# A weight load moved behind a store, and two gathers that index by columns of the slot table

### What is the reference?

```python
# L0_attn_ref: h = mamba2(rmsnorm(x)) + x, then moe(rmsnorm(h)), h + x_moe
def moe(x, gate_w, w1, w2):
    xf = x.reshape(T, D_MODEL)                       # T = 1024, D_MODEL = 256
    logits = xf @ gate_w.T                           # 8 experts
    vals, idx = lax.top_k(logits, TOP_K)             # TOP_K = 2
    wts = jax.nn.softmax(vals, axis=-1)
    combine = jnp.sum(jax.nn.one_hot(idx, NUM_EXPERTS) * wts[..., None], axis=1)
    h = silu(jnp.einsum('td,efd->tef', xf, w1))      # w1: 8 x 1024 x 256
    eo = jnp.einsum('tef,edf->ted', h, w2)           # w2: 8 x 256 x 1024
    out = jnp.einsum('ted,te->td', eo, combine)
# L0_ffn_ref: layernorm(relu(x @ up)**2 @ down + (x @ expert) * sum of top-2 gate logits)
```

### Which lines change?

The load of expert 7's W2 is issued behind the store of the last batch's `xf` instead of ahead of it, and its two waits go (the wait for `xf` stands ahead of it now). The gathers of tiles 0 and 1 index by columns 0 and 1 of `slot` itself instead of by copies of them in `idx_in`; the later gathers go on copying. The count of GpSimd's chain is two lower from there on.

```diff
                     for e in (3, 4, 5):
                         late(e)
-                    sp.wait_ge(s["ssq_ps"], BATCH)
-                    sp.wait_ge(s["o_ps"], BATCH)
-                    late(7)
                 if not last:
                     decay_rows(b + 1, False)
                     store_base(b)
                 sp.wait_ge(s["xf_ready"], HALF * (b + 1))
                 sp.dma_start(xf_s[at, :].rearrange("(a p) d -> p a d", p=P), xf[:]).then_inc(s["xf_stored"], 16)
                 if last:
+                    late(7)
                     sp.wait_ge(s["dn_ps"], HALF * BATCH)
                     late(6)
                     store_base(b)
@@
-            def fetch(par):
+            def fetch(par, at):
                 gp.indirect_dma_start(xg[par], None, xf_s,
-                                      bass.IndirectOffsetOnAxis(ap=idx_in[par][:, :].bitcast(U32), axis=0))\
+                                      bass.IndirectOffsetOnAxis(ap=at.bitcast(U32), axis=0))\
                     .then_inc(gathered[par], 16)
@@
                 copy_idx(chain, idx_in[par], t)
                 chain.settle_alone()
-                fetch(par)
+                fetch(par, idx_in[par][:, :])
@@
-            for par in range(2):
-                copy_idx(chain, idx_in[par], par)
-            chain.settle_alone()
-            for par in range(2):
-                fetch(par)
+            for t in range(2):
+                fetch(t, slot[:, t:t + 1])
@@
-            done += 1
+            done -= 1
```

### What does the profiler show before the change?

The page is one execution under the profiler, slowest core; times in us unless marked ns, Lnnn a source line. Parts: engine busy times, 40 slices in busy tenths (PEclk is TensorE's granted clock), DMA queues, the critical chain, the costliest instruction groups (busy, mean ns, idle before and its releaser), DMA issues.

```text
span 342.6 us, 6305 instructions
## 1 busy us (share of the span) xinstructions
PE 300.9 (88%) x1684; PEld 255.0 (74%) x1685; DVE 249.4 (73%) x500; ACT 182.5 (53%) x303; POOL 134.4 (39%) x194
## 2 busy tenths in 40 slices
PE   1999989998999989898643999999999999999970
PEld 1887678786887768667432878988899888988860
DVE  3287878576858579596794588888887888788860
ACT  1765444832845544821123665577656776577710
POOL 5430155204621165220126125656454454545431
PEclk9999999999999999999866799999999999999995
DMA  7934997500050001407955011321312122221311
GB/s 245 362 133 186 417 407 272 167 32 0 1 215 0 33 0 72 145 31 251 350 167 165 18 49 31 49 46 31 46 31 44 33 36 40 44 33 31 46 31 15
DMA packets 22654, 36.86 MB, mean 108 GB/s; under 512 B 1760, under 2 KB 17680, under 8 KB 22640
## 3 DMA queue, kind: packets, MB, share of 16 engines
q1 hardware_dynamic: 18656, 31.05, 25.9%
q0 software_dynamic: 3984, 5.64, 9.7%
HBM read 31.64 MB, written 5.04 MB: 107 GB/s over the span
## 4 chain that ended last, share of the span: by engine, by line
PE 40%; DVE 5%; DMA 4%; SPq 3%; issue 2%; POOL 1%; ACT 1%; DVEq 0%; ACTq 0%; POOLq 0%
PE bank L796 16%; PE bank L1094 9%; PE bank L1103 8%; PE bank L1084 4%; SPq L364 3%; DMA xf_s<-xf 3%; PE bank L1060 1%; DMA xn<-xf_s,idx_in 1%; DVE w2s L1271 1%; DVE w2s L1281 1%; DVE w2s L1286 1%; POOL out L551 0%; DVE w2s L1328 0%; DVE w_lo L1470 0%; DVE w_lo L1477 0%
## 5 line engine op out<-in xcount | busy, mean ns | idle before, releaser
L796 PE MATMUL bank<-xhT,dense 128*128 128x256 f32 x272 | 62.8, 387 | 0.0
L796 PEld LDWEIGHTS bank<-xhT,dense 128*128 128x128 f32 x272 | 52.3, 195 | 7.5
L1470 DVE TENSOR_TENSOR w_lo<-w1s,w_hi 128x1024 fp32r<-128x1024 f32 x42 | 49.5, 1220 | 4.2 <-issue 2.5
L739 ACT CAST w_hi<-w1s 128x1024 fp32r x42 | 42.0, 1049 | 10.0 <-DVE tile_ei L1453 9.4
L752 ACT CAST w_hi<-w2s 128x1024 fp32r x20 | 20.9, 1047 | 43.8 <-PE bank L1103 43.6
L551 POOL DMA_INDIRECT out<-xf,idx_out x19 | 31.5, 1655 | 31.6 <-DVE xf L1532 28.2
L1094 PE MATMUL bank<-w2s,xres_h1T 128*128 x160 | 38.0, 380 | 0.9 <-DVE xres_h1T L1485 0.9
L796 PE MATMUL bank<-w_hi,xT_hi 128*128 128x512 f32 x80 | 34.3, 428 | 1.7 <-DVE xT_lo L1461 1.6
L898 PE MATMUL bank<-dense,w2s 128*128 128x256 f32 x128 | 35.5, 417 | 0.0
L533 POOL DMA_INDIRECT xn<-xf_s,idx_in x23 | 26.0, 1129 | 19.3 <-POOL idx_in L530 13.0
L796 PE MATMUL bank<-w_hi,xT_lo 128*128 128x512 f32 x80 | 32.5, 406 | 0.0
(11 more groups left out here) (206 smaller groups left out, 587.0 us busy)
## 6 DMA issues: line engine op xcount, KB each, us to landing
w1s<-in_w1T SPq DMA_DIRECT2D x8, 1024.0 KB, 15.1
w2s<-in_w2T SPq DMA_DIRECT2D x8, 1024.0 KB, 11.7
dense<-da_s SPq DMA_DIRECT2D x8, 512.0 KB, 4.1
w2s<-q_s SPq DMA_DIRECT2D x4, 512.0 KB, 4.0
dense<-in_in_projT SPq DMA_DIRECT2D x1, 1160.0 KB, 6.1
dense<-in_up SPq DMA_DIRECT2D x1, 1024.0 KB, 8.2
dense<-in_down SPq DMA_DIRECT2D x1, 1024.0 KB, 11.2
out<-sh SPq DMA_DIRECT2D x4, 256.0 KB, 3.3
```

Of the source, the lines that this page charges most:

```text
L739: act.copy(w1_hi[:, par:par + 1, k], w1s[:, bass.ds(e, 1), k]).then_inc(s["w1_hi_ready"], 1)
L796: ins = pe.matmul(out_, l, r, start=(n == 0), stop=(n == len(pairs) - 1))
L1470: ve.tensor_tensor(w1_lo[:, par:par + 1, k], w1s[:, bass.ds(e, 1), k], w1_hi[:, par:par + 1, k].bitcast(F32), ALU.subtract).then_inc(s["w1 ...
```

### How long did it take before?

| | before |
|---|---|
| time, median of 3 runs | 344.57 us (344.16 to 345.37) |
| profiled execution, its time | 344.77 us |
| profiled execution, its span | 342.6 us |
| TensorE busy | 300.9 us (88%) |
| VectorE busy | 249.4 us (73%) |
| ScalarE busy | 182.5 us (53%) |
| GpSimd busy | 134.4 us (39%) |
| DMA moved | 36.86 MB, mean 108 GB/s |

### Faster or slower?

The kernel now needs 1.3% less time.

| | before | after |
|---|---|---|
| time, median of 4 runs each, side by side | 344.93 us (344.16 to 345.37) | 340.08 us (339.51 to 341.11) |
| ratio of times | | 0.9865, 95% interval 0.9833 to 0.9897 |
| profiled execution, time and span | 344.77 and 342.6 us | 339.86 and 337.9 us |
| TensorE busy | 300.9 us (88%) | 299.9 us (89%) |
| GpSimd busy | 134.4 us (39%) | 135.9 us (40%) |

The three runs of the kernel before that are named above the change gave 344.57 us; 344.93 has one more. The change makes the kernel 1.35% faster, about 4.7 us. The busy times hardly change (TensorE 1.0 us less, GpSimd 1.5 us more); a wait got shorter. SyncE's queue in the timeline of the kernel after (start us, us, what) shows the new order: five W2, the store, two W2.

A forecast was written before the change was run, and what follows sets the result against it. The tensor engine waits for the first gather, held by a store queued behind a megabyte. Starting the gather 3.3 us earlier, with loads even and a small possible extra, takes 344.6 us to 341.0 us, range 339.4 to 342.7.

The forecast's parts named there:

- one megabyte ahead of a store in SyncE's queue: Store of the expert input: data complete at 167.69 us, held by the megabyte ahead at 348 GB/s, landing at 177.73.
- The store's landing: Without the seventh W2 ahead of it, the store lands about 3.0 us earlier, near 174.7 us.
- the new last condition: Before the first gather: the slot table, written only at 176.23 us, becomes what the gather waits for last.
- The gather's start: First gather starts near 176.3 us instead of 179.57, 3.3 us earlier, which should reach the kernel's end.
- the copies and their settling: Two index copies between store and first gather go away with their settling, 1.8 us, as gathers read the table.
- The gather's length: First gather still takes 4.83 us from start to landing, so it would land at 181.1 us.
- both loads as even: Seventh W2 now ends about when the gather starts, eighth meets it less; the two are taken as even.
- quieter queues: Small extra gain if the first gather meets less traffic: up to 1 us, until the split weights bind.
- The stated way to no gain: Seventh W2 shares DMA engines with the gathers; first takes 3.3 us longer, time 344.6 us; within 0.3% chance 0.09.
- the floor: First expert's product: the rest of its weights is split by 181.18 us, about when the gather would land, 181.1.
- TensorE's low clock might end earlier: Possible small extra gain at the tensor engine, with no amount of its own given.

### Why was the prediction right?

The forecast was 341.0 us (339.4 to 342.7); the measured time is 340.08. The direction and its main cause were right, and two terms of the sum were mis-sized in opposite directions.

**The cause: one megabyte ahead of a store in SyncE's queue.** The prediction said that the store of the experts' input, whose data was complete at 167.69 us but which landed at 177.73, was held by the seventh W2 (expert 7's, 1 MB) ahead of it, and that the first gather and everything behind it hung on that. It was so. With the order of these two transfers alone changed, and the index copies kept, the kernel took 340.84 us beside 344.26 (ratio 0.9885, 0.9855 to 0.9914), and the stretch from the issue of the first W2 that is loaded late (expert 1's) to the first expert product fell from 31.26 to 26.93 us; the whole change brings it to 26.71. The order makes 4.33 of the 4.55 us. The shares don't add up, though: direct indexing alone, with the store left behind the seventh W2, already gave ratios of 0.9908 and 0.9941 in two runs. Either edit alone brings the first gather forward; the order does it reliably and direct indexing does not, as told below. The Trainium skill, "DMA: Bandwidth & Descriptors", section "Queues, rings and completion order", says that an engine takes the descriptors of one ring in their order. The trace agrees: the store landed after 7.3 us instead of 9.4 with a megabyte less ahead of it.

**The store's landing: 3.0 us earlier was forecast, 2.4 measured** (177.73 to about 175.3). It doesn't matter, because either is ahead of the slot table (which rows each tile gathers), written by 175.85, which was rightly named as the new last condition.

**The gather's start: 3.3 us earlier was forecast, 2.75 measured.** The failed step is that the gather would begin at once when the table is written. It began 0.97 us later (175.85 to 176.82). That was partly made up by luck: the table was written 0.38 us earlier than the 176.23 that the forecast took over, because TensorE, for whose result VectorE waited 0.62 us before, was at its full clock (granted clock 0.93 from 165 to 170 us, against 0.70 before). Nothing in the forecast counted on this, and whether the edit has a part in it is open: in the three kernels with the store first the granted clock there was 0.93 to 1.00, with the store in its old place it was 0.92 in one profiled execution and 0.66 to 0.71 in the others. With index copies kept and the order changed the gather began 1.45 us behind the table (177.83 to 179.28). So once the table is the last condition, direct indexing is worth 0.48 us. The forecast counted the copies and their settling as 1.8 us; behind the landed store they had been 1.84 us, of which direct indexing took away 1.54.

**The gather's length: 4.83 us was taken over from before, 3.0 measured.** This is the larger error, 1.8 us on the good side. The prediction named "quieter queues" for up to 1 us but set both loads as even. They aren't: with the eighth W2 held back in the kernel before until the first gather had landed, and nothing else changed, that gather took 3.06 us and the kernel 342.53 us (ratio 0.9954, 0.993 to 0.9977). The eighth W2 (expert 6's, the last) is issued near 178.7 us in the kernels before and after; the gather started at 179.57 ran into it, the one started at 176.82 was through by 179.9. The earlier start therefore paid 1.8 us on top of itself.

**The stated way to no gain** was that the seventh W2, now beside the gathers, would lengthen the first by 3.3 us. It did not: the gather took 3.0 us. The seventh W2 landed 9.1 us after its issue at 168.88, near 178.0, so it did overlap the gather, but only with its tail. The windows of the kernel after (stretch, us, busy by engine, clock, DMA share, GB/s) show 24 and 13 GB/s there, beside 375 GB/s next to the gather before:

```profile
176.00:177.00 1.00, 1.00 (x4) 0.82 (x3) 0.86 (x5) 0.62 (x1) 0.18 (x1) 0.50 0.07 24
177.00:178.00 1.00, 1.00 (x4) 0.81 (x3) 0.93 (x5) 1.00 (x2) 1.00 (x1) 0.50 0.04 13
```

and before:

```profile
181.00:182.00 1.00, 0.00 (x0) 0.00 (x0) 0.18 (x1) 0.00 (x0) 0.70 (x2) 0.84 1.08 375
```

The real danger was in another load. With direct indexing alone, the store still behind the seventh W2, the gather began at 177.80, 0.84 us ahead of the eighth W2's issue, and still took 6.38 us in the profiled execution, which lasted 344.17 us; the whole saving was lost there, while the median was 341.38. With the order alone changed the gather began 1.45 us ahead of that issue (179.28 and 180.73) and took 3.09 us; in the whole change it began 1.92 us ahead.

**What bounds the first product now.** The prediction put the end of the first W1's split at 181.18 us as the floor. That floor was reached: the gathered rows were there by 179.9, and VectorE split them only at 181.43, right behind the first W1. So in this execution the path led through ScalarE's rounding of that W1 (to 178.38 us) and VectorE's split of it, and no longer through the gather. The floor itself rose by 0.3 us: the split began 0.36 us earlier but took 3.05 us instead of 2.36, as GpSimd, free earlier, now multiplies its hit table at the same time. With these products held back until the first rows were split, W1's split took 2.36 us again, and the next one, beside which they then ran, took 3.72. The Trainium skill, "SBUF — State Buffer", section "SBUF: two separate sides", says that a VectorE operation with two inputs in SBUF and a GpSimd operation that reads SBUF contend for one port pair, which the one that starts first holds for its whole instruction. The trace agrees that they contend, as GpSimd's three products took 4.26 us instead of 2.56; which instruction waited for which isn't shown.

**A small gain from the clock.** The prediction allowed that TensorE's low clock might end earlier. The first product took 5.49 us before, all of it at the lower level (1.2 GHz; granted clock 0.51 from 186 to 192 us), and 5.09 us after, as the clock rose to 2.4 GHz within it. The engine had been multiplying since 181.89 when it rose, near 186.4; before, since 186.12 until near 191.8. This takes the gap from 4.23 to 4.62 us at the product's end, and the next transposes to 4.84. The prediction gave no amount for this. With the eighth W2 held back, and with direct indexing besides, the product started 2.2 and 3.3 us earlier than before and still took 5.49 us; in the two other kernels with the store first it took 5.13 and 5.24. So an earlier start alone doesn't secure this gain, and whether the order does stays open.

Put together, against the 3.6 us by which the forecast lay below the kernel before: 2.75 (start) + 1.8 (length) - 0.3 (the split and its order on VectorE) + 0.6 (clock) = 4.85 us, beside 4.82 at the last scatter and about 4.7 in the ratio of the times. The rest of the tile loop passed the gain on unchanged: its period of 7.0 us is TensorE's own in both kernels. That the forecast of 341.0 us missed by only 0.9 is in part luck: the gather's start came 0.5 us short, while 1.5 us at the gather and the split and 0.6 us of clock came on top, where the forecast had left 0.3 us for both. What stays open is how direct indexing alone has executions of 340.3 to 343.2 us when its two profiled ones are at 344.2 and 344.8; that the gather sometimes passes the eighth W2 is only argued.

### What carries over to other kernels?

A small transfer on which the next stage waits belongs ahead of large loads that are wanted later: look for stores whose data is ready long before they land, and count the megabytes issued ahead of them. When a start is moved, ask which transfer it used to collide with and which it meets now; here the length of the gather changed by 1.8 us and was worth more than the removed copies. Work removed ahead of a wait pays only until the next condition: taking away the copies brought the gather's start 1.1 to 1.5 us closer to the store's landing and only 0.48 us closer to the table.

### What was not expected of the hardware?

- A gather that competes with a 1 MB load doesn't get a small, fixed delay: it took 3.0 to 3.3 us alone, and 4.83, 6.31 or 6.38 us beside the load, and in the kernel before and in the first run with direct indexing alone it landed at 184.40 and 184.18 us although it had started 1.8 us apart. It landed within 0.5 us of the load, which landed near 184.1 and 184.6.
- The gather's reaction depends on what releases it: 0.3 us after a landed store (177.50 to 177.80), 0.97 us after VectorE's table (175.85 to 176.82). Why is open.
- VectorE's two-input splits and GpSimd's two-input products, each alone 2.36 and 2.56 us, took 3.72 and 3.99 us when run together.
